# Wavelet mixer with linear attention and SwiGLU: 1/den spread over the channels by SBUF DMAs in place of TensorE and ScalarE

### Which function is being tuned?

```python
def linear_attention(x, num_heads):          # x: (2, 1024, 512), 16 heads of d = 32
    h = x.reshape(B, N, num_heads, d)
    q = jax.nn.elu(h) + 1.0
    kv = jnp.einsum('bnhd,bnhe->bhde', q, h)
    z = q.sum(axis=1)
    num = jnp.einsum('bnhd,bhde->bnhe', q, kv)
    den = jnp.einsum('bnhd,bhd->bnh', q, z)[..., None] + ATTN_EPS
    return (num / den).reshape(B, N, C)
# x = layernorm(x + synthesis(linear_attention(low), highs))       x: (2, 4096, 512)
# x = layernorm(x + (silu(x @ wg.T) * (x @ wu.T)) @ wd.T)          hidden 1536
```

### What was edited?

1. The sums for `den` are no longer accumulated over the four chunks into one tile of 16 partitions. Each chunk's matmul, now with 32 weight columns (each of its 4 heads 8 times), writes its own 32 partitions of the PSUM bank.
2. `den` and its reciprocal are made on 128 partitions in place of 16, in the same two VectorE instructions.
3. SyncE's queue spreads the reciprocal: for each chunk one DMA from SBUF to SBUF reads 32 partitions and writes each row 4 times, so that the 128 partitions of `att[:, c, :]` hold it. In the loop these four DMAs are issued at (0, 8); in the prologue, behind the loads of `xt` and ahead of the four stores of zeros.
4. The spreading matmuls and ScalarE's copies are gone, in loop and prologue; the multiplication waits for the numerator's matmul and for its DMA.
5. `att` has a buffer for each chunk, and no longer uses part of `x1` in the prologue. One small constant load is gone.

```diff
-        z_heads = sb("z_heads", [P, NC, HEADS])
-        head_of = sb("head_of", [P, NC, HEADS])
-        spread = sb("spread", [HEADS, NC, P])
-        den = sb("den", [HEADS, QW])
+        z_heads = sb("z_heads", [P, NC, HEAD])
+        head_of = sb("head_of", [P, HEAD])
+        den = sb("den", [P, QW])
...
-        att = sb("att", [P, 2, QW])
+        att = sb("att", [P, NC, QW])
...
+            def dens(j, batch, _):                                   # SyncE
+
+                hold(sp, den_step, 2 * (j + 1))
+                for c in ((2, 3, 0, 1) if first(j) else range(NC)):
+
+                    rows = den[c * HEAD:(c + 1) * HEAD, :]
+                    sp.dma_start(att[:, c, :],
+                                 rows[:, None, :].to_broadcast([HEAD, CHUNK_HEADS, QW])).then_inc(ld_att[c], 16)
...
+            dens(0, 0, 0)
             hold(sp, set_dve, 1)
             for dram in (q_dram, h2_dram):
...
                 for c in range(NC):
-                    mm = pe.matmul(ps_y[0:HEADS, 0:QW], z_heads[:, c, :], q_in[:, c, :], start=(c == 0),
-                                   stop=(c == NC - 1))
+                    mm = pe.matmul(ps_y[c * HEAD:(c + 1) * HEAD, 0:QW], z_heads[:, c, :], q_in[:, c, :],
+                                   start=True, stop=True)
                 mm.then_inc(den_ready, 1)
...
             def attend(j, batch, c):                                  # TensorE
                 if c == 0:
-                    pe.wait_ge(den_step, 2 * (j + 1))
-                    pe.wait_ge(x1_lo_ready, SUBS * j)
                     pe.wait_ge(s_out, SUBS * j)
                 else:
                     pe.wait_ge(att_done, NC * j + c)
-                pe.matmul(ps_y[:, 0:QW], spread[:, c, :], den[:, :], start=True, stop=True)
                 pe.matmul(ps_x[:, 0:QW], kv_blocks[:, c, :], q_in[:, c, :], start=True, stop=True
                           ).then_inc(qk_ready, 1)
...
-            def attend(j, batch, c):                                  # ScalarE
-                act.wait_ge(qk_ready, NC * j + c + 1)
-                act.wait_ge(syn2_step, N_SYN2 * (NC * j + c - 1))
-                nc.scalar.activation(att[:, c % 2, :], ps_y[:, 0:QW], ACT.Copy).then_inc(rden_out, 1)
...
-                V.tensor_scalar(den[:, :], ps_y[0:HEADS, 0:QW], ATTN_EPS, None, ALU.add).then_inc(den_step, 1)
+                V.tensor_scalar(den[:, :], ps_y[:, 0:QW], ATTN_EPS, None, ALU.add).then_inc(den_step, 1)
...
             def attend(j, batch, c):                                  # VectorE
-                dve.wait_ge(rden_out, NC * j + c + 1)
-                V.tensor_tensor(att[:, c % 2, :], ps_x[:, 0:QW], att[:, c % 2, :], ALU.mult).then_inc(att_done, 1)
+                dve.wait_ge(qk_ready, NC * j + c + 1)
+                dve.wait_ge(ld_att[c], 16 * (j + 1))
+                V.tensor_tensor(att[:, c, :], ps_x[:, 0:QW], att[:, c, :], ALU.mult).then_inc(att_done, 1)
```

More of the change, by code:

```diff
@@ L114 @@
             ("norm3", 0), ("s", (3, 1)), ("norm3", 1), ("norm3", 2), ("norm3", 3)]
-CLOSE_ACT = [("h1", 0), ("low", (0, 0)), ("low", (1, 0)), ("h_conv", (2, 0)), ("attend", 2), ("low", (0, 1)),
-             ("attend", 3), ("h1", 1), ("h_conv", (3, 0)), ("low", (1, 1)), ("attend", 0), ("exp4", 1),
-             ("attend", 1), ("low", (2, 0)), ("low", (3, 0)), ("h_conv", (2, 1)), ("h_conv", (3, 1)), ("norm1", 0),
+CLOSE_ACT = [("h1", 0), ("low", (0, 0)), ("low", (1, 0)), ("h_conv", (2, 0)), ("low", (0, 1)),
+             ("h1", 1), ("h_conv", (3, 0)), ("low", (1, 1)), ("exp4", 1),
+             ("low", (2, 0)), ("low", (3, 0)), ("h_conv", (2, 1)), ("h_conv", (3, 1)), ("norm1", 0),
              ("norm1q", 0), ("low", (2, 1)), ("norm1", 1), ("norm1q", 1), ("normq", 0), ("norm1", 2),
@@ L136, with mixer_ffn @@
 RING = 4
-HEADS = C // HEAD
-def mixer_ffn(nc, x_tok, x_chan, taps, gamma, beta, edge, weights, identity, block_mask, head_mask, head_spread,
-              out):
+CHUNK_HEADS = P // HEAD
+COPIES = HEAD // CHUNK_HEADS
+def mixer_ffn(nc, x_tok, x_chan, taps, gamma, beta, edge, weights, identity, block_mask, head_mask, out):
     q_dram = nc.dram_tensor("q_scratch", [P, BATCHES, NC, SEQ // 4 + 3], F32, kind="Internal").ap()
@@ L207, in mixer_ffn @@
         l2_odd = pro[:, 4112:4112 + NC * M2].rearrange("p (c n) -> p c n", c=NC)
-        att_pro = x1[:, 4:8, :].rearrange("p t n -> p (t n)")[:, 0:NC * QW].rearrange("p (c n) -> p c n", c=NC)
         diag_z = z[:, :, :].rearrange("p t n -> p (t n)")
@@ L248, in mixer_ffn @@
         h1_first, low_first, high1_step = sem("h1_first"), sem("low_first"), sem("high1_step")
-        den_ready, den_step, qk_ready, rden_out, att_done = (sem("den_ready"), sem("den_step"), sem("qk_ready"),
-                                                             sem("rden_out"), sem("att_done"))
+        den_ready, den_step, qk_ready, att_done = sem("den_ready"), sem("den_step"), sem("qk_ready"), sem("att_done")
+        ld_att = [sem(f"ld_att{c}") for c in range(NC)]
         syn2_step, syn1a_step, syn1b_step = sem("syn2_step"), sem("syn1a_step"), sem("syn1b_step")
@@ L400, in next_bands @@
                 load_bands(j, batch)
-            steps = {"low1": low1, "keys": keys_store, "norm2": after_norm2, "bands": next_bands}
+            def dens(j, batch, _):
[4 more added lines that the diff above has]
+                                 rows[:, None, :].to_broadcast([HEAD, CHUNK_HEADS, QW])).then_inc(ld_att[c], 16)
+            steps = {"low1": low1, "keys": keys_store, "norm2": after_norm2, "bands": next_bands, "dens": dens}
             def pro_h2_store(a):
@@ L420, in _ @@
                 load_xa(1, c)
-            for dst, src in ((mask[:, :], block_mask), (head_of[:, :, :], head_mask),
-                             (spread[:, :, :], head_spread), (edge_sb[:, :], edge),
+            for dst, src in ((mask[:, :], block_mask), (head_of[:, :], head_mask),
+                             (edge_sb[:, :], edge),
                              (gamma_b[:, :], gamma), (beta_b[:, :], beta)):
@@ L547, in norm3 @@
                 pe.wait_ge(x1_ready, s + 1)
-                if t == 0:
-                    pe.wait_ge(att_done, NC * (j + 1))
+                if first(s):
+                    pe.wait_ge(den_step, 1)
                 else:
@@ L685, in pro_attend @@
                 n = (2, 3, 0, 1).index(c)
-                wide, narrow = ((ps_x, ps_y), ps_gu[0])[n % 2]
+                bank = (ps_x, ps_gu[0][0])[n % 2]
                 if n == 0:
-                    pe.wait_ge(den_step, 2)
                     pe.wait_ge(blocks_step, N_BLOCKS)
@@ L694, in pro_attend @@
                     pe.wait_ge(att_done, n - 1)
-                pe.matmul(narrow[:, 0:QW], spread[:, c, :], den[:, :], start=True, stop=True)
-                pe.matmul(wide[:, 0:QW], kv_blocks[:, c, :], q_in[:, c, :], start=True, stop=True
+                pe.matmul(bank[:, 0:QW], kv_blocks[:, c, :], q_in[:, c, :], start=True, stop=True
                           ).then_inc(qk_ready, 1)
@@ L724, in pro_low_band @@
                                                    (256, span_odd(half), (LOW_O, ATT_O))):
-                    todo = [(src, n, k) for src, part in zip((h2_in, att_pro), parts) for n, k in part]
+                    todo = [(src, n, k) for src, part in zip((h2_in, att), parts) for n, k in part]
                     for at_, (src, n, k) in enumerate(todo):
@@ L858, in norm3 @@
                                      ).then_inc(x1_hi_ready, 1)
-            early = {"low1": low1, "band2": band2, "high1": high1, "attend": attend, "synth2": synth2,
-                     "norm1": norm1, "norm3": norm3, "turn": turn}
+            early = {"low1": low1, "band2": band2, "high1": high1, "synth2": synth2, "norm1": norm1, "norm3": norm3, "turn": turn}
             late = {"exp": exp, "norm1q": norm1q, "normq": normq, "normx": normx}
@@ L957, in pro_diags @@
                     scaled(dst, ident[:, :], c, n).then_inc(diag_syn_ready, 1)
[L959 to L963, removed]
             def pro_h1_first(half):
@@ L1019, in _ @@
                 pro_keys(a, 0)
-            closing = {"h_conv": pro_h1_copy, "low": pro_low_band, "h1": pro_h1_first, "attend": pro_attend,
+            closing = {"h_conv": pro_h1_copy, "low": pro_low_band, "h1": pro_h1_first,
                        "exp4": lambda pair: pro_keys(PER_BATCH, pair), "norm1": lambda t: norm1(0, 0, t),
@@ L1141, in _ @@
             load_weights(0, PIECES)
-            pool.wait_ge(ld_const, 96)
+            pool.wait_ge(ld_const, 80)
             for t in range(DSUB):
@@ L1248, in blocks @@
                 for c in range(NC):
-                    V.tensor_scalar(z_heads[:, c, :], head_of[:, c, :], z_sum[:, c:c + 1], None, ALU.mult
+                    V.tensor_scalar(z_heads[:, c, :], head_of[:, :], z_sum[:, c:c + 1], None, ALU.mult
                                     ).then_inc(blocks_step, 1)
@@ L1268, in synth2 @@
                 u = M2 + 1
```

(19 more changed lines are left out.)

### What did one profiled run look like?

How to read it: one execution, slowest core, us unless ns; L and a number is a source line. 1 busy time by engine, 2 the same in 40 slices (tenths; PEclk the granted TensorE clock), 3 DMA queues, 4 the chain that set the end, 5 groups by cost and what they waited for, 6 DMA issues and landing times.

```text
span 1286.9 us, 19447 instructions
## 1 busy us (share of the span) xinstructions
PE 1238.5 (96%) x6000; PEld 637.3 (50%) x6000; DVE 981.1 (76%) x1921; ACT 688.6 (54%) x1427; POOL 365.6 (28%) x794
## 2 busy tenths in 40 slices
PE   8998899989999999989999999999999999999998
PEld 6876444445444444445444444444444444444443
DVE  7988799959999599975998479946997499935231
ACT  6854653467445763467544663466445663466332
POOL 0025314144132431243241431233132424043101
PEclk9999899999999999999999999999999999999999
DMA  7694610017000320015000220013000400010000
GB/s 244 209 218 93 194 37 33 2 58 222 16 33 24 128 78 25 9 40 175 18 33 9 102 88 26 9 50 131 16 33 24 155 17 33 0 64 2 25 9 33
DMA packets 47269, 87.36 MB, mean 68 GB/s; under 512 B 8400, under 2 KB 24016, under 8 KB 46304
## 3 DMA queue, kind: packets, MB, share of 16 engines
q1 hardware_dynamic: 45472, 81.81, 19.7%
q0 software_dynamic: 1728, 4.72, 2.1%
HBM read 66.04 MB, written 25.19 MB: 71 GB/s over the span
## 4 chain that ended last, share of the span: by engine, by line
PE 38%; issue 20%; DVE 14%; ACT 8%; POOL 8%; DVEq 0%; POOLq 0%; ACTq 0%
PE ps_up L575 6%; PE ps_up L576 6%; PE ps_gate L575 6%; PE ps_gate L576 6%; PE ps_down L593 5%; PE ps_down L594 5%; DVE low L1187 3%; DVE hid L1542 3%; POOL rs L1118 3%; DVE h_f L1555 2%; DVE s_chan L1187 2%; ACT junk L1030 1%; ACT junk_r L845 1%; PE ps_y L559 1%; POOL rs L1115 1%
## 5 line engine op out<-in xcount | busy, mean ns | idle before, releaser
L575 PE MATMUL ps_gate<-x_hi,w 128*128 128x512 f16 x768 | 292.1, 380 | 3.1 <-DVE x_lo L1350 2.4
L575 PE MATMUL ps_up<-x_hi,w 128*128 128x512 f16 x768 | 291.4, 379 | 0.8 <-DVE h_f L1555 0.5
L576 PE MATMUL ps_gate<-x_lo,w 128*128 128x512 f16 x768 | 292.1, 380 | 0.0
L593 PE MATMUL ps_down<-w,hid 128*128 128x512 f16 x768 | 291.9, 380 | 0.0
L594 PE MATMUL ps_down<-w,hid 128*128 128x512 f16 x768 | 291.7, 380 | 0.0
L576 PE MATMUL ps_up<-x_lo,w 128*128 128x512 f16 x768 | 291.3, 379 | 0.0
L1555 DVE SCALAR_TENSOR_TENSOR h_f<-ps_up,h_f 128x512 f32<-128x512 f32 x192 | 130.8, 684 | 148.0 <-ACT h_f L1048 90.0
L1048 ACT ACTIVATE h_f<-ps_gate 128x512 f32<-128x512 f32 x192 | 111.7, 586 | 90.3 <-PE ps_gate L576 90.2
L1040 ACT ACTIVATE hid<-h_f 128x512 f16<-128x512 f32 x192 | 119.8, 624 | 72.2 <-DVE h_f L1555 71.7
L1542 DVE TENSOR_TENSOR hid<-h_f,hid 128x512 f16<-128x512 f32 x192 | 143.5, 748 | 3.3 <-ACT hid L1040 1.5
L575 PEld LDWEIGHTS ps_up<-x_hi,w 128*128 128x128 f16 x768 | 75.3, 98 | 93.6 <-DVE h_f L1555 3.4
(11 more groups left out here) (249 smaller groups left out, 1891.6 us busy)
## 6 DMA issues: line engine op xcount, KB each, us to landing
xt<-x_tok SPq DMA_DIRECT2D x64, 256.0 KB, 2.7
out<-z SPq DMA_DIRECT2D x64, 256.0 KB, 2.0
xa<-x_chan SPq DMA_DIRECT2D x28, 515.0 KB, 5.5
xb<-x_chan SPq DMA_DIRECT2D x7, 2060.0 KB, 8.3
w<-weights POOLq DMA_DIRECT2D x12, 384.0 KB, 11.8
q_in<-q_scratch SPq DMA_DIRECT2D x7, 518.0 KB, 8.2
h_in<-h_scratch SPq DMA_DIRECT2D x7, 518.0 KB, 9.2
h_scratch<-h SPq DMA_DIRECT2D x7, 512.0 KB, 10.9
```

The source lines that it names most:

```text
L575: pe.matmul(ps_gu[k % 2][g][:, :], w, x1_hi[:, b, c, :], start=(c == 0), stop=False)
L576: mm = pe.matmul(ps_gu[k % 2][g][:, :], w, x1_lo[:, b, c, :], start=False, stop=(c == NC - 1))
L593: pe.matmul(ps_d[t % 2][:, :], h_hi[:, k, t * P:(t + 1) * P], w, start=(k == 0), stop=False)
```

### How long did it take before?

| | before |
|---|---|
| median of 3 runs | 1291.25 us (1288.1 to 1293.55) |
| the profiled execution: time, span | 1288.71 us, 1286.9 us |
| TensorE (PE) busy | 1238.5 us, 96% |
| VectorE (DVE) busy | 981.1 us, 76% |
| ScalarE (ACT) busy | 688.6 us, 54% |
| GpSimd (POOL) busy | 365.6 us, 28% |
| mean granted TensorE clock | 0.994 |

### What was expected?

TensorE was taken to set the loop's pace, with VectorE nearly full too. Spreading matmuls -13, den sums -3.5 and prologue DMAs +5 summed to -11.5 us, about 1280 us, range 1269 to 1290.

### What happened to the run time?

Run time went up by 0.57%.

The changed kernel takes 1298.15 us (median of 15 runs, 1294.55 to 1301.61) against 1291.07 us before (15 runs, 1288.1 to 1293.55). The ratio is 1.0057, with a 95% interval of 1.0046 to 1.0069: slower by 0.6%, where 0.9% faster was forecast.

What follows compares the result with a forecast made beforehand.

Steps and rivals of the forecast that it cites:

- den sums that overlap: Den sums, 1.93 us a tile: four matmuls writing different partitions may overlap, saving 0.5 us a tile, 3.5 us in all.
- The step of the prologue: Prologue: spreads queue behind `xt` loads, first lands at 88 us; VectorE slips about 5 us, nearly all reaching the end.
- The step of the loop: Loop attends: 28 spreading matmuls of 0.63 us removed, 17.6 us; three quarters reach the end, 13 us.
- The DMAs of the loop: Loop: spreading DMAs have some 18 us between the reciprocal and the first attend and cost nothing.
- The way to the other side: Spreads land after 91 us, prologue loses 10 us or more, VectorE holds back loop gain, sums cost more: 1294 us; slower 0.09.

### Why was the prediction wrong?

The prediction was 1280 us, made of -13 us for the spreading matmuls, -3.5 us for den sums that overlap, and +5 us for late DMAs in the prologue. The kernel took 1298.15 us, 7.1 us more than before instead of 11 less.

**Main cause of the outcome.** In the prologue VectorE and TensorE stand still for the four DMAs that spread 1/den. They are issued at 74.26 us, right behind 1 MB of `xt` loads in the same queue and beside seven weight loads, 2.75 MB, in another, and land 20.4 us later (the median of the four); in the loop the same transfer lands in 2.7 us. VectorE is idle 10.77 us for the first. With the prologue's spread put back on TensorE and ScalarE, and the changed loop kept, the kernel took 1288.6 us: the prologue's DMAs cost 9.5 us by the medians, more than the whole loss of 7.1 us; the difference, about 2.5 us, is what the changed loop gives. With only the four `xt` loads moved behind the spreads it took 1289.53 us, and the first multiplication stood at 88.29 us instead of 94.94. With only the weights held back until the spreads had landed it stood at 83.84 us (83.38 before the change), in a single run. So both causes are real: what lies ahead in the own queue, and the share of the DMA engines that the other queue takes.

The Trainium skill (DMA: Bandwidth & Descriptors, Queues, rings and completion order) says that each DMA engine takes turns between the queues that have work for it, and takes the descriptors of one ring in order. Both runs agree with it: the spreads' landing fell from 20.4 to 14.2 us without the loads ahead, and to 7.4 us without the other queue.

**The step of the prologue.** The mechanism was right (the DMA engines are full there and the spreads go behind `xt` in the same queue) and its size wrong. The estimate was 88 us for the first landing and a slip of 5 us; the first multiplication started at 94.94 us, the start of the loop slipped by 12.24 us in the profiled executions, and by the medians the DMAs cost 9.5 us. What failed is the reckoning with the 15.2 us that an `xt` load took: the spreads come behind all four of those, while the weights' queue, in the 20.7 us from the first issue to the first use, moved 2.75 MB to the 2.12 MB of their own queue. 88 us is about what was measured once `xt` was out of the way (88.29 us).

**The step of the loop.** The prediction read the loop's pace from TensorE, busy in all of each 10 us stretch, and let three quarters of its saving reach the end. This failed, and it is the larger error: 16.5 us of gain were forecast (13 for the spreading matmuls, 3.5 for the den sums), and the changed loop by itself gave about 2.5 us, 14 us less; the prologue's error is 4.5 us. TensorE did lose the work, even more than was summed, 4.6 us per tile and 32 us in all. But VectorE was busy 57.2 of the first 62 us behind the den sums of a tile, and its own few gaps did not close when TensorE became quicker. TensorE turned the saving into waits for VectorE (2.3 us) and ScalarE (1.4 us), 3.7 us of new waits in a tile whose length went from 140.7 to 140.4 us. That VectorE took over as the limit is shown by leaving out two of its taps (multiply-adds of the synthesis) per chunk, 6.6 us of its busy time per tile: by itself this made the kernel before 4.5 us faster, and with it the changed loop was 20.9 us faster than the loop before. The rest of the 32 us did not come out there either; in the tile looked at 1.0 us is a wait for ScalarE 5 us behind the den sums, which stayed, and the remainder wasn't traced.

**What was right.** The four den matmuls that write different partitions overlap: 1.93 us became 0.65 us for the eight records, a saving of 1.3 us per tile where 0.5 had been put. The Trainium skill (TensorE: Matmul & The Clock Gate, Part 3: Packing small matmuls) states that matmuls in different 32-column tiles run at the same time, and gives 2.38x for three of them; here four give 1.93 / 0.65 = 3.0x, against four that add up in one tile of 16 columns. The DMAs of the loop cost nothing that shows, as the prediction said: they land in 2.7 us, and the changed loop is no slower. What the end of ScalarE's copies gave by itself was not measured.

**The way to the other side** that the prediction named, spreads that land after 91 us in the prologue while VectorE holds back the loop's gain, is what happened, except that the separate den sums cost less and not more. Its chance was set much too low: both of its parts could be read from the trace before, the one from the queue's contents, the other from VectorE, busy 28.10 of the first 30 us behind the den sums of a tile.

### What carries over to other kernels?

In this kernel a stretch in which the busiest engine is at 100% and another at 91 to 94% had two limits: work taken from the first was worth nearly nothing until the second lost some too. So price a saving by the gaps of the second engine, not by a share of the first one's. The small DMA on the critical path cost here what lay ahead of it in its queue, at the share of the engines that this queue got; so read what is outstanding at the moment of its issue, and issue it ahead of bulk loads that are needed later. The same change can be worth something in the loop and cost more than that in the one-time part ahead of it: add the two up by themselves.

### What did the runs show of the hardware that I had not expected?

- A DMA from SBUF to SBUF of 129.5 KB that reads each row of 32 partitions four times landed in 2.6 to 2.7 us on quiet DMA engines and in 20.4 us (median of four) on full ones.
- Four fp32 matmuls of 32 weight columns into four column tiles took 0.65 us against 1.93 us for four that add up in one tile of 16 columns.
- With the spreading matmul gone, the numerator's fp32 matmul behind it got shorter as well: 0.54 us from its start to the next matmul's before (194.26 to 194.80), 0.43 us after (206.43 to 206.86). From the start of the matmul ahead to the first of the pair it was 0.31 us (193.32 to 193.63) and is 0.22 us (206.21 to 206.43). So the removal gave 0.83 us and not the 0.63 us between the two starts. Why the neighbours get shorter no run here shows.
